# First-node attention written into the node rows, edge flags inside the bias product, and a last stage in groups of four tiles

## What was changed

Node n was row n mod 125 of tile n // 125; it becomes row n // 80 of tile n mod 80, so that several tiles of one row lie side by side in memory (`by_slot`). The attention adds its differences to rows 0 to 63 of `x1_d` in place and keeps the old rows in `first_d`, which the end of the convolution copies back; the row of position 63 goes into the second norm's mean. The `has` flags go to memory as rows, and each tile loads its row twice, as weights of the bias product, whose other operand now holds the shift too. Node rows come in pairs of tiles. The last stage takes four tiles at a time, works in place in `y`, and adds the offset by a short product.

```diff
+def by_slot(rows_d):
+    return rows_d.rearrange("(p t) d -> p (t d)", t=T)
...
 # few_node_attention
                 sp.dma_start(h[:, :], x1_d[0:MAXN, :]).then_inc(S["loaded"], 16)
+                norm.sp_has(sp)
+                sp.wait_ge(S["loaded"], 16)
+                sp.dma_start(first_d, h[:, :]).then_inc(S["first_out"], 16)
+                sp.wait_ge(S["moved_ready"], 1)
+                sp.dma_start(x1_d[0:MAXN, :], moved[:, :]).then_inc(S["moved_out"], 16)
+                sp.wait_ge(S["moved_out"], 16)
+                sp.wait_ge(S["first_out"], 16)
...
 # convolve, GpSimd
-                def base(x):
-                    p = x.par
-                    pool.wait_ge(x1_in[p], 32 * (x.turn + 1))
-                    g.tensor_tensor(x1[p][:, :], x1[p][:, :],
-                                    (mix.first_mix if x.is_zero() else mix.rest_mix)[0:ROWS, :],
-                                    ALU.add).then_inc(based[p], 1)
...
 # convolve, SyncE
+                def load_pair(x):
+                    b = half(x)
+                    if x.again():
+                        sp.wait_ge(y_ready[1], x.turn - 1)
+                    for lo_, hi_ in ROWS_CUT:
+                        sp.dma_start(x1[b][lo_:hi_, :], by_slot(x1_d)[lo_:hi_, ds(D * x.num, 2 * D)]) \
+                            .then_inc(x1_in[b], 16)
+
+                def load_flags(x):
+                    sp.wait_ge(conv_ready[x.par], x.turn)
+                    for row in (64, 96):
+                        sp.dma_start(flags[x.par][row:row + 1, :].bitcast(F32), has_d[ds(x.num, 1), :]) \
+                            .then_inc(flags_in[x.par], 16)
+
                 def body(at):
+                    if (x := at(3)) and x.par == 0:
+                        load_pair(x)
                     if x := at(1):
-                        p = x.par
-                        sp.wait_ge(y_ready[p], x.turn)
-                        for a, b in ROWS_CUT:
-                            sp.dma_start(x1[p][a:b, :], x1_d[ds(ROWS * x.num + a, b - a), :]).then_inc(x1_in[p], 16)
+                        load_flags(x)
...
 # convolve, TensorE
                 def last_weights(x):
                     p = x.par
-                    t_.matmul(conv_p[p][:, 0:D], n.ones[:, :], n.bias[:, :], start=False, stop=False)
+                    pe.wait_ge(flags_in[p], 32 * (x.turn + 1))
+                    t_.matmul(conv_p[p][:, 0:D], flags[p][:, :], n.bias[:, :], start=False, stop=False)
...
 # convolve, VectorE
                 def add(x):
                     p = x.par
                     dve.wait_ge(conv_ready[p], x.turn + 1)
-                    z = y[0:ROWS, ds(D * x.num, D)]
-                    v.scalar_tensor_tensor(z, n.shift_w[0:ROWS, :], s.has[:, ds(x.num, 1)],
-                                           conv_p[p][:, 0:D], ALU.mult, ALU.add).then_inc(conv_read[p], 1)
-                    dve.wait_ge(conv_read[p], x.turn + 1)
-                    dve.wait_ge(based[p], x.turn + 1)
-                    v.scalar_tensor_tensor(z, z, 0.0, x1[p][:, :], ALU.max, ALU.add).then_inc(y_ready[p], 1)
+                    if p == 0:
+                        dve.wait_ge(x1_in[half(x)], 32 * (x.lap + 1))
+                    v.scalar_tensor_tensor(y[0:ROWS, ds(D * x.num, D)], conv_p[p][:, 0:D], 0.0, x1_of(x),
+                                           ALU.max, ALU.add).then_inc(y_ready[p], 1)
...
 # finish_nodes (G = 4 tiles a group, X = 4 buffers of node rows)
+                        for u in range(G):
+                            tile = part(group(x), u)
+                            nc.gpsimd.tensor_tensor(tile, tile, b.gain[0:ROWS, :], ALU.mult).then_inc(applied, 1)
...
+                for x in range(GROUPS):
+                    pe.wait_ge(x1_in[x % X], 32 * (x // X + 1))
+                    for u in range(G):
+                        if x:
+                            pe.wait_ge(z_ready[u], x)
+                        t_.matmul(z_p[u][:, 0:D], c.ident[0:ROWS, 0:ROWS], part(x1[x % X], u), start=True, stop=False)
+                        t_.matmul(z_p[u][:, 0:D], b.ones[:, :], b.offset[:, :], start=False, stop=True) \
+                            .then_inc(based[u], 1)
...
+                def add(x, u):
+                    p = x.par
+                    dve.wait_ge(based[u], x.num + 1)
+                    dve.wait_ge(applied, G * x.num + u + 1)
+                    v.tensor_tensor(part(group(x), u), z_p[u][:, 0:D], part(group(x), u), ALU.add) \
+                        .then_inc(z_ready[u], 1)
```

More of the change, by code:

```diff
@@ L167, in staggered_pairs, with divide @@
     second(T // 2 - 1)
-def divide(v, dve, link, out, x, rows):
-    link(v.tensor_scalar(out[0:rows, :], x[0:rows, :], -62.0, 1.0 / ROWS, ALU.add, ALU.mult))
+def divide(v, dve, link, out, x, rows, by):
+    link(v.tensor_scalar(out[0:rows, :], x[0:rows, :], -(by - 1) / 2, 1.0 / by, ALU.add, ALU.mult))
     link(v.tensor_scalar(out[0:rows, :], out[0:rows, :], ROUND, None, ALU.add))
@@ L581, in is_zero, with sweep @@
         return isinstance(self.i, int) and self.num == 0
-def sweep(eng, body, period, ahead, behind, ring=None):
+def sweep(eng, body, period, ahead, behind, ring=None, count=T):
     lo = 1 - (-behind // period)
-    hi = (T - ahead) // period
+    hi = (count - ahead) // period
     def fixed(s):
         def at(k):
-            return Tile(period, 0, s + k, ring) if 0 <= s + k < T else None
+            return Tile(period, 0, s + k, ring) if 0 <= s + k < count else None
         body(at)
@@ L599, in sweep @@
             body(lambda k, c=c: Tile(period, i, c + k, ring))
-    for s in range(hi * period, T + behind):
+    for s in range(hi * period, count + behind):
         fixed(s)
@@ L1514, in second_layer_buffers @@
     n.w_hi, n.w_lo = keep("w_hi", [128, KC, D], F32R), keep("w_lo", [128, KC, D], F32R)
[L1515 to L1518, removed]
+    n.bias = keep("bias", [128, D], F32R)
+    n.rest_col = keep("rest_col", [128, KC])
+    return n
 def second_layer_weights(nc, ctx, semaphores, wq_d, wk_d, wv_d, wo_d, proj_d, g_d, b_d, w_d, bias_d):
@@ L1548, with __init__ @@
 class FirstNorm:
-    def __init__(self, nc, own, semaphores, c, acc, w, o, sums_p, row_p, wide_p):
-        self.nc, self.c, self.acc, self.w, self.o = nc, c, acc, w, o
-        self.sums_p, self.row_p, self.wide_p = sums_p, row_p, wide_p
+    def __init__(self, nc, own, semaphores, c, acc, w, o, has, has_d, sums_p, row_p, has_p):
+        self.nc, self.c, self.acc, self.w, self.o, self.has, self.has_d = nc, c, acc, w, o, has, has_d
+        self.sums_p, self.row_p, self.has_p = sums_p, row_p, has_p
         def sb(name, shape):
@@ L1561, in __init__, with sp_has @@
             sb(m, [128, KC]) for m in ("a_col", "s_col", "var", "mean", "logv"))
-        self.shift_row = sb("shift_row", [1, D])
+        self.s_pair = sb("s_pair", [128, KC, 128])
+        self.has_rows = sb("has_rows", [T, ROWS])
         self.sums_ready, self.chain, self.var_ready, self.log_ready, self.rstd_ready, self.shift_ready, \
-            self.row_ready, self.row_kept, self.wide_ready, self.scaled, self.high, self.bias_high = (
+            self.row_ready, self.scaled, self.high, self.shift_high, self.has_turned, self.has_kept, \
+            self.has_out, self.bias_high = (
                 semaphores.take(f"n_{m}") for m in (
                     "sums_ready", "chain", "var_ready", "log_ready", "rstd_ready", "shift_ready", "row_ready",
-                    "row_kept", "wide_ready", "scaled", "high", "bias_high"))
+                    "scaled", "high", "shift_high", "has_turned", "has_kept", "has_out", "bias_high"))
+    def sp_has(self, sp):
+        sp.wait_ge(self.has_kept, 1)
+        sp.dma_start(self.has_d, self.has_rows[:, :]).then_inc(self.has_out, 16)
+        sp.wait_ge(self.has_out, 16)
     def pe_sums(self, pe):
+        self.nc.tensor.transpose(self.has_p[0:T, 0:ROWS], self.has[0:ROWS, :], self.c.ident[0:ROWS, 0:ROWS]) \
+            .then_inc(self.has_turned, 1)
         for j in range(2):
@@ L1599, in act_row @@
         act.wait_ge(self.row_ready, 1)
-        self.nc.scalar.copy(self.shift_row[:, :], self.row_p[0:1, 0:D]).then_inc(self.row_kept, 1)
+        self.nc.scalar.copy(self.o.bias[64:128, :], self.row_p[64:128, 0:D]).then_inc(self.shift_high, 1)
     def dve_scale(self, dve):
@@ L1608, in link @@
             dve.wait_ge(self.chain, done[0])
+        v.memset(self.s_pair[:, :, :], 0.0)
+        dve.wait_ge(self.has_turned, 1)
+        v.tensor_copy(self.has_rows[:, :], self.has_p[0:T, 0:ROWS]).then_inc(self.has_kept, 1)
         dve.wait_ge(self.sums_ready, 1)
         column_variance(v, link, self.sums_p, self.mean, self.a_col, self.var, self.var_ready)
-        v.tensor_copy(o.ones[:, :], self.c.ones[0:64, 0:ROWS])
         dve.wait_ge(w.loaded, w.all)
-        v.tensor_copy(o.bias[:, :], w.bias_row[:, :]).then_inc(self.bias_high, 1)
+        v.tensor_copy(o.bias[0:64, :], w.bias_row[:, :]).then_inc(self.bias_high, 1)
         dve.wait_ge(self.bias_high, 1)
```

(142 more changed lines are left out.)

163 lines of the change are left out of this document (79 added, 84 removed).

## The program it belongs to

```python
xn = _batchnorm(x, norm1_g, norm1_b)
agg = jax.ops.segment_sum(xn[edge_index[0]], edge_index[1], num_segments=N)
agg = agg / jnp.maximum(deg, 1.0)[:, None]
conv_out = jax.nn.relu(agg @ W_conv + b_conv)
# h_dense: (32, 64, D); all nodes are of one batch, so only rows 0..63 take part in the
# random-feature attention, and h_attn of every later node is that of position 63
...
h_attn = attn[batch, pos]
return _batchnorm(conv_out + h_attn + h, norm2_g, norm2_b)
# and behind it: x = _layernorm(x + that)
```

## Baseline

| | before |
|---|---|
| time, median of 3 runs (range) | 2187.52 us (2186.95 to 2192.1) |
| the profiled execution: its span | 2187.5 us |
| busy in the span: TensorE, VectorE, ScalarE, GpSimd | 84%, 82%, 49%, 51% |
| 1800 to 1900 us (convolution): TensorE, VectorE, GpSimd busy | 89.75, 90.03, 66.19 us |
| the same: granted clock, DMA share, GB/s | 1.00, 0.33, 96 |
| 2100 to 2187 us (last stage): TensorE, VectorE, GpSimd busy | 71.94, 71.17, 54.60 us |
| the same: granted clock, DMA share, GB/s | 0.98, 0.79, 239 |

### Profiler output for the unedited kernel

The page is one execution under the profiler, slowest core; times in us unless marked ns, Lnnn a source line. Parts: engine busy times, 40 slices in busy tenths (PEclk is TensorE's granted clock), DMA queues, the critical chain, the costliest instruction groups (busy, mean ns, idle before and its releaser), DMA issues. The chain is left out here.

```text
span 2187.5 us, 43011 instructions
## 1 busy us (share of the span) xinstructions
PE 1829.2 (84%) x7907; PEld 1259.4 (58%) x7907; DVE 1796.9 (82%) x4615; ACT 1077.5 (49%) x2684; POOL 1115.9 (51%) x1456
## 2 busy tenths in 40 slices
PE   6399969999999995888888884566669998986997
PEld 3287558888888884665565553233436666664332
DVE  8988868888888886899999997354438988986897
ACT  6598945555555553555555553122123443442555
POOL 0031025555555551576666667455206666663675
PEclk9999979999999997989988987799869999998999
DMA  0000048888888784555555552888303333332787
GB/s 3 0 0 0 0 131 250 246 245 249 247 245 243 247 250 149 170 158 153 156 157 157 156 155 68 264 238 234 120 15 89 96 95 93 95 96 62 241 256 227
DMA packets 181136, 331.29 MB, mean 151 GB/s; under 512 B 36638, under 2 KB 77598, under 8 KB 181092
## 3 DMA queue, kind: packets, MB, share of 16 engines
q1 hardware_dynamic: 123852, 214.77, 30.9%
q0 software_dynamic: 46080, 95.55, 16.1%
q10 hardware_dynamic: 11160, 20.48, 3.1%
HBM read 214.70 MB, written 144.34 MB: 164 GB/s over the span
## 5 line engine op out<-in xcount | busy, mean ns | idle before, releaser
L1089 POOL TENSOR_TENSOR b_xr<-b_mixed,b_xr 126x512 f32<-126x512 f32 x80 | 119.2, 1490 | 104.2 <-DVE b_mixed L1304 104.2
L640 PE MATMUL v_conv_p<-n_w_hi,v_hi 128*125 128x512 f32 x320 | 139.1, 435 | 34.0 <-issue 32.5
L1157 PE MATMUL b_acc_p<-b_pv,b_group 126*126 126x512 f32 x160 | 100.6, 715 | 68.4 <-DVE b_recip L1298 68.1
L776 POOL DMA_INDIRECT x_rows<-a_x1n,a_empty_idx x80 | 81.6, 1020 | 143.1 <-ACT a_x1n L869 134.2
L1434 PE MATMUL g_sum_p<-g_rows,g_group 126*126 126x512 f32 x160 | 98.4, 700 | 64.8 <-issue 64.8
L2162 POOL TENSOR_TENSOR f_x<-f_x,offset 125x512 f32<-125x512 f32 x80 | 113.4, 1433 | 71.9 <-DMA f_x<-x_rows 71.8
L1314 DVE TENSOR_TENSOR column_sums<-column_sums,b_sq 126x512 f32<-126x512 f32 x80 | 147.7, 1846 | 2.4 <-ACT b_sq L1216 2.4
L640 PE MATMUL b_v_p<-wv_hi,b_xd_hi 128*126 128x512 f32 x320 | 144.7, 452 | 0.0
L1923 POOL TENSOR_TENSOR v_x<-v_x,rest_mix 125x512 f32<-125x512 f32 x79 | 112.6, 1425 | 46.1 <-DMA v_x<-x_rows 44.9
L641 PE MATMUL b_v_p<-wv_lo,b_xd_hi 128*126 128x512 f32 x320 | 136.1, 425 | 0.0
L640 PE MATMUL a_q_p<-wq_hi,a_xs_hi 128*126 128x512 f32 x320 | 133.8, 418 | 2.3 <-DVE a_xs_lo L917 2.3
(11 more groups left out here) (465 smaller groups left out, 5833.9 us busy)
## 6 DMA issues: line engine op xcount, KB each, us to landing
source_rows<-a_xs SPq DMA_DIRECT2D x80, 252.0 KB
destination_halves<-a_xd_hi SPq DMA_DIRECT2D x80, 252.0 KB
destination_halves<-a_xd_lo SPq DMA_DIRECT2D x80, 252.0 KB
b_xd_hi<-destination_halves SPq DMA_DIRECT2D x80, 252.0 KB, 3.1
b_xd_lo<-destination_halves SPq DMA_DIRECT2D x80, 252.0 KB, 3.4
b_xr<-source_rows SPq DMA_DIRECT2D x80, 252.0 KB
group_sums<-g_total SPq DMA_DIRECT2D x80, 252.0 KB
a_xn<-in_x SPq DMA_DIRECT2D x80, 224.0 KB
```

The costliest lines, as they stand in the source:

```text
L640: t.matmul(out, xh, w_hi[:, k, :], start=(k == 0), stop=False)
L776: g.indirect_dma_start(x1_d, bass.IndirectOffsetOnAxis(empty_idx[p][:, :], 0), x1n[p][:, :], None, bounds_check=N - 1, oob_is_err=False).t ...
L1089: g.tensor_tensor(xr[u][:, :], mixed[p][:, :], xr[u][:, :], ALU.add).then_inc(mixed_ready[p], 1)
L1157: t_.matmul(acc_p[p][:, 0:D], group[p][:, :], pv[p][:, 0:D], start=True, stop=True)
```

## Measured

Slower: a run takes 7.9% more time than it did.

The kernel after takes 2363.23 us (median of 4 runs, 2360.1 to 2365.84) beside 2189.05 us before (median of 4 runs): a ratio of 1.0794, 95% interval 1.0778 to 1.0811. It is slower by 174 us, more than twice the 75 us that were forecast, though to the side forecast.

What follows compares the result with a forecast made beforehand. The prediction took TensorE and VectorE together to bound the convolution, with TensorE then waiting for flags, and VectorE and transfers the last stage. It summed 2187 + 100 - 27 + 4 to about 2262 us, range 2195 to 2315.

Steps and rivals of the forecast that it cites:

- 100 us lost in the convolution: Convolution: late flag rows lengthen each pair of tiles from 8.6 to 10.7 us, 84 us, about 100 with the clock.
- 27 won in the last stage: Last stage: deeper prefetch, larger packets and one short product leave near 1.85 us a tile instead of 2.19, about 27 us won.
- 4 lost at the attention's end: End of the attention: added stores and waits there cost 4 us.
- The wait for the flags: Convolution: flags issued behind the pair load land 4.6 us after VectorE's addition begins; TensorE stands about 3 us in every pair.
- The clock: Convolution: the granted clock may fall in TensorE's gaps, raising the loss from 84 to about 100 us.
- TensorE's need: Convolution: TensorE needs 3.85 us from one bias product to the next, so freeing VectorE wins at best 36 us.

## Afterwards

### Why the forecast had the right side and less than half the size

**The main cause.** The change is slower because of two matters of order and timing that have nothing to do with its arithmetic. The flag rows of every second tile are issued behind a pair load that must wait for VectorE: TensorE waits for them 38 times, 128.0 us in all, and its granted clock in the convolution falls from 0.99 to 0.83. And in the last stage GpSimd multiplies 80 tiles without a break, which holds one small VectorE instruction for 77.6 us. With the flags issued first alone the kernel took 2161.01 us; with that and gaps of 0.08 us between GpSimd's multiplications 2089.16 us, 0.9543 of the kernel before (0.9522 to 0.9564). The two cost 274 us together; the rest of the change is worth 100 us.

**Where the miss lies.** The forecast's terms were 100 us lost in the convolution, 27 won in the last stage and 4 lost at the attention's end (they add up to 2264 us; it gives 2262). Measured were 130.0 lost, 43.3 lost and 2.8 lost: 70 us of the miss lie in the last stage and 30 in the convolution. The forecast also set the convolution before at 344 us, where its window has 353.6.

**The last stage was forecast to gain 27 us and lost 43.3; here the step failed.** The forecast took VectorE and the transfers as all that was left to set the stage's pace, and put the effect of GpSimd's multiplications on VectorE at nothing. Before, 48 of GpSimd's 80 additions waited for a load, and VectorE came in between: its products with two SBUF operands took at most 1.80 us. After, GpSimd waits for no load. The product of mean and deviation, with both operands in SBUF, stays open until GpSimd ends. With the moments in PSUM the same product takes at most 0.163 us and the stage 143.6 us instead of 218.9; with GpSimd's multiplications parted at most 1.19 us, and the stage 149.8 us. The Trainium skill, "SBUF — State Buffer", section "Who interferes with whom", says that a VectorE instruction with two SBUF inputs contends with a GpSimd instruction that reads SBUF. On which instruction is held the trace agrees: VectorE's additions, with one operand in PSUM, took 0.69 us beside the same multiplications. Without the hold the stage took 140.3 to 149.8 us in the three builds that lack it, 26 to 35 us less than before, so the rest of that term was about right.

**The wait for the flags was forecast, and its mechanism held.** The forecast had the flags arrive 4.6 us after the addition starts and TensorE stand about 3 us in each pair; the trace shows 4.91 us (1804.83 to 1809.74) and a mean of 3.4 us (128.0 / 38).

**The clock was the term of the sum that was mis-sized in the convolution.** The forecast gave it 16 of the 100 us. It cost some 73 us: with the flags late the same 1356 products kept TensorE busy for 355.54 us, at a clock of 0.83, and with the flags in time for 282.95 us, at 0.99. Behind one such wait the matmuls start 0.42 us apart instead of 0.24. These 72.6 us and the 128.0 us of waits are the whole distance between the two convolutions, 483.6 and 283.9 us.

**TensorE's need was mis-sized too, the other way.** The forecast took 3.85 us a tile as what TensorE needs, so that at most 36 us could be won. It was 3.48 us: the 3.85 held some 0.4 us that TensorE loses around the 64-row bias product, which the change turns into a 128-row one. The kernel before with a 128-row bias product alone had quickest steps of 3.48 us too, and stayed at 2190.53 us, ratio 1.0007 (0.9992 to 1.0021), as VectorE was the slower engine. With VectorE freed as well, and both faults mended, the convolution takes 287.3 us instead of 353.6, a gain of 66 us. No run frees VectorE and keeps the 64-row product; by an estimate from 3.85 us a tile TensorE's products alone would then take 308 us. VectorE was freed by more than the operation that was taken out: its busy time fell from 319.21 to 201.54 us, and that operation had 58.4 of the 118. Most of the rest is in two that stayed, the addition of the node rows (1.29 us in the mean before, 0.69 after) and that to the column sums (0.93 and 0.68). Before, GpSimd's row additions overlapped them: one addition of the node rows took 1.96 us around a row addition of 1.28, and 0.69 us without one. That this is the hold of the last stage on a small scale fits the times, but no run of its own shows it.

**The attention's end** was given 4 us. The convolution's first product starts 2.8 us later than before, and from 2.8 us earlier to 2.6 us later in the other builds of the change: it explains none of the miss.

### What to carry to other kernels

An engine that issues transfers in program order passes on the wait of whatever stands ahead (here 38 waits, 128.0 us): put small transfers that the bounding engine needs soon ahead of large ones that wait for a later event. When an engine is freed of its waits, ask which other engine worked in the gaps. A GpSimd run without a break is worth parting by a wait, or its VectorE neighbour is worth an operand in PSUM: the longest hold fell from 77.6 us to 1.19 and 0.16 us. An engine's quickest step in a trace is an upper bound of what it needs, not the need itself, as long as gaps stand in it.

### What the runs showed of the hardware

- A VectorE instruction with two SBUF operands was held through some 63 GpSimd instructions in a row (77.6 us, with one started every 1.22 us), not through one. Gaps of about 0.08 us between them cut the hold to 1.19 us. The Trainium skill, "SBUF — State Buffer", section "Summary: rules for kernel authors", says that of two such instructions the second to issue blocks until the first finishes; here it blocked until the run of them had ended, and the measurement decides.
- A product with 64 rows of weights among products with 125 and 128 rows cost TensorE time on both sides: 0.52 us from the transposes to it and 0.42 us from it to the next product, instead of 0.35 and 0.31 us with 128 rows. From one bias product to the next the quickest steps took 3.8 and 3.48 us.
- The same convolution code ran at a granted clock of 0.83, 0.88 and 0.90 in three builds that differ only in the last stage, and took 483.6, 455.9 and 446.4 us, with nearly the same waits (128.0, 122.8 and 122.2 us); the rest is TensorE's busy time for the same products, 355.54, 333.06 and 324.22 us. The kernel after lay within 5.7 us in its four runs; what sets the clock apart between the builds stays open.
